# Attention with 32x32 transposes on VectorE and 32x32 context products on TensorE

## What was changed

Probabilities are turned on VectorE, in blocks of 32x32: the 32 queries of a block lie along the columns afterwards, and the 32 keys of a key block on the partitions of the same quadrant of queries. A context product is then 32 keys by 32 columns of v, for one quadrant `quad` of queries and one head `j`, over the same quadrant of all four tiles (128 columns). v of a group is projected with its columns on the partitions, turned on VectorE, stored to DRAM, and loaded four times, once to each quadrant of partitions (`vrep`). A key block `b` has 16 products, ordered by quadrant, then head; each quadrant has a PSUM bank of its own. The products of a head group run in three slots of the next group, and those of the last group in two parts behind the loop (tiles 0 to 2 of its order, then the last). Two steps are a slot: the scores of a slot are four plain f32 products of 32 rows each (two halves of the keys, two heads), from `qpair` and `kpair`, which ScalarE writes with the bias straight from PSUM. Splits of Wq, Wk, Wv and Wo go to ScalarE and GpSimd. The order of the tiles differs in each group, with five rows of turned probabilities.

```diff
-                    mm = pe.matmul(out, qst[a % 2][:, j, t * P:(t + 1) * P], kst[a % 2][:, j, cols], start=True, stop=True)
+                wait_if(pe, max_done, 2 * k)
                 for half in range(2):
+                    for head in range(2):
+                        rows = slice((2 * half + head) * DH, (2 * half + head + 1) * DH)
+                        mm = pe.matmul(ps_s[head][:, half * CH:(half + 1) * CH], qpair[a % 2][rows, j // 2, t * P:(t + 1) * P],
+                                       kpair[a % 2][rows, j // 2, :], start=True, stop=True)
...
-            def turn(s):
-                pe.wait_ge(exp_done, s + 1)
-                for half in range(2):
-                    wait_if(pe, pT_out[half], s)
-                    for m in range(NK // 2):
-                        kt = half * (NK // 2) + m
-                        tr = pe.transpose(ps_pT[half][:, m * P:(m + 1) * P], row[s % RING][:, kt * P:(kt + 1) * P], ident[:])
-                    tr.then_inc(pT_ready, 1)
...
-                for kt in tiles:
-                    for j in range(GH):
-                        mm = pe.matmul(ps_ctx[j * DH:(j + 1) * DH, 0:P], vst[:, kt, cols], probT[w % 2][:, j, kt, :],
-                                       start=(kt == 0), stop=(kt == NK - 1))
+            def burst(n, lo, hi):
+                a, tiles = PARTS[n]
...
+                cols = slice(tiles[0] * DH, (tiles[-1] + 1) * DH)
+                for b in range(lo, hi):
+                    for quad in range(GH):
+                        for j in range(GH):
+                            out = ps_b[j * DH:(j + 1) * DH, quad, cols] if n < NG else bank[quad][j * DH:(j + 1) * DH, 0:DH]
+                            mm = pe.matmul(out, vrep[quad * DH:(quad + 1) * DH, j, b, :],
+                                           turned(a, tiles, j, b, quad), start=(b == 0), stop=(b == NB - 1))
...
+            for k in range(SLOTS):
+                a, i = divmod(k, GSLOTS)
+                if a and i == 0:
+                    turn_rb(a - 1)
+                if a and i in BURST_AT:
+                    burst(a - 1, *BURST_AT[i])
+                for _ in range(MM_AT.get(k, 0)):
...
+                    project(n, m, m + 1)
+                    done += 1
+                if k + 1 < SLOTS:
+                    scores(k + 1)
...
+            burst(NG - 1, 0, NB)
+            burst(NG, 0, NB // 4)
...
+            burst(NG, NB // 4, NB)
...
+            def turn(s):
+                a, t, j = step_of(s)
+                dve.wait_ge(exp_done, s + 1)
+                if s % (GH * NT) == GH:
+                    wait_if(dve, pv_done, a)
+                dve.transpose(pT[:, ROW_OF[a][t], j, :], row[s % RING][:]).then_inc(pT_done, 1)
...
+            for k in range(SLOTS):
+                a, i = divmod(k, GSLOTS)
...
+                softmax_in(2 * k)
+                softmax_in(2 * k + 1)
+                if a and i == 3:
+                    finish_context(a - 1)
+                if k:
+                    turn(2 * k - 2)
+                    turn(2 * k - 1)
```

More of the change, by code:

```diff
@@ L42 @@
 NK = S // P
+NB = S // DH
 UNITS = NG * NT
 STEPS = UNITS * GH
+SLOTS = STEPS // 2
+GSLOTS = SLOTS // NG
 HALF = D // 2
 TERMS = 3
-KR = TERMS * DH
+PROJ_MM = TERMS * KT
 RING = 9
[L49 to L52, removed]
+ROWS = 5
 EPS = 1e-5
@@ L82, in wait_if, with step_of, proj_ends @@
         eng.wait_ge(sem, value)
+def step_of(s):
+    un, j = divmod(s, GH)
+    a, i = divmod(un, NT)
+    return a, ORDER[a][i], j
+def proj_ends():
+    ends, done = {}, 0
+    for k in range(SLOTS):
+        for _ in range(MM_AT.get(k, 0)):
+            done += 1
+            if done % PROJ_MM == 0:
+                ends.setdefault(k, []).append(len(START_PROJ) + done // PROJ_MM - 1)
+    return ends
 class Memory:
@@ L129, in build_program @@
         at += width
-    freq, turns, bada, bq, bk, b1, g2, beta2 = (params[n] for n, _ in PARAMS)
+    freq, turns, bada, bq, bk, bv, b1, g2, beta2 = (params[n] for n, _ in PARAMS)
     stats2, mom2, rstd2 = (small[n] for n in ("stats2", "mom2", "rstd2"))
-    eps, negmax, rowsum, rinv, poison, rb, rbT = (small[n] for n in ("eps", "negmax", "rowsum", "rinv", "poison", "rb", "rbT"))
+    eps, negmax, rowsum, rinv, poison, rsel = (small[n] for n in ("eps", "negmax", "rowsum", "rinv", "poison", "rsel"))
@@ L135, in build_program @@
     at_xT, at_xF = mem.room(16 * KB), mem.room(16 * KB)
[L136 to L142, removed]
+    at_kq = [mem.room(8 * KB) for _ in range(2)]
@@ L145, in build_program @@
+    at_wraw, at_wpart = mem.room(4 * KB), mem.room(12 * KB)
+    at_vrep, at_row_ring = mem.room(16 * KB), mem.room(RING * 4 * KB)
+    at_maskneg, at_cn, at_rb = mem.room(8 * KB), mem.room(8 * KB), mem.room(4 * KB)
+    at_pT = mem.room(ROWS * 16 * KB)
     xT = [[put(at_xT + p * 8 * KB, f"xT{p}", [P, KT, CH], F32R) for p in range(2)],
           [put(at_xF + p * 8 * KB, f"xF{p}", [P, KT, CH], F32R) for p in range(2)]]
-    kst = [put(at_kst[r], f"kst{r}", [KR, GH, S], F32R) for r in range(2)]
@@ L148, in build_program @@
[L148 to L156, removed]
@@ L157, in build_program @@
-    vst = put(at_v, "vst", [P, NK, D])
+    kpair = [put(at, f"kpair{r}", [P, GH // 2, CH]) for r, at in enumerate(at_kq)]
+    qpair = [put(at + 4 * KB, f"qpair{r}", [P, GH // 2, OWN]) for r, at in enumerate(at_kq)]
+    w_of = [[put(at_wpart + (2 * m + p) * 2 * KB, f"wqkv{m}_{p}", [P, KT, P], F32R) for p in range(2)] for m in range(3)]
+    raw_of = [put(at_wraw + m * 2 * KB, f"wqkv_raw{m}", [P, KT, P]) for m in range(2)]
+    vrep = put(at_vrep, "vrep", [P, GH, NB, DH])
+    vscr = [nc.dram_tensor(f"vscr{a}", [GH, DH, NB * DH], F32, kind="Internal").ap() for a in range(NG)]
@@ L166, in build_program @@
[L166 to L173, removed]
@@ L185, in build_program @@
-    w_part = [[put(a + p * 4 * KB, f"w_part{r}_{p}", [P, 2, D], F32R) for p in range(2)]
[L186 to L190, removed]
+    vfull = put(at_cn + 6 * KB, "vfull", [P, CH])
@@ new lines, in build_program @@
+    vturn = [put(at_cn + 2 * KB, "vturn", [P, NC, CH]), put(at_wpart, "vturn_last", [P, NC, CH])]
+    rb, rbT = put(at_rb, "rb", [P, NT, P]), put(at_rb + 2 * KB, "rbT", [P, NT, P])
+    pT = put(at_pT, "pT", [P, ROWS, GH, S])
+    silu = put(at_pT, "silu", [P, KT, ADA_W])
+    xfull = [put(at_pT + (4 + 2 * r) * KB, f"xfull{r}", [P, CH]) for r in range(2)]
+    ada_row = put(at_pT + 8 * KB, "ada_row", [P, 2 * P])
+    xin = [put(at_pT + (16 + 8 * c) * KB, f"xin{c}", [P, NK // 2, D]) for c in range(2)]
@@ new lines, in build_program @@
+    ada = put(at_pT + 32 * KB, "ada", [P, KT, 2 * D])
+    mask8 = put(at_pT + 64 * KB, "mask8", [P, NT, S], U8)
+    wo_raw = put(at_kq[0], "wo_raw", [P, KT, D])
+    wo = [put(at_xF + p * 8 * KB, f"wo{p}", [P, KT, D], F32R) for p in range(2)]
+    bo, b2 = put(at_wraw, "bo", [P, D]), put(at_wraw + 2 * KB, "b2", [P, D])
+    cT = [[put(at_kq[1] + (2 * r + p) * 2 * KB, f"cT{r}_{p}", [P, KT, P], F32R) for p in range(2)] for r in range(2)]
+    x2 = put(at_row_ring, "x2", [P, NT, D])
+    out_sb = put(at_row_ring + 8 * KB, "out_sb", [P, NT, D])
@@ new lines, in build_program @@
+    at_row0, at_row1, at_row2, at_row3, at_row4 = (at_pT + r * 16 * KB for r in range(ROWS))
+    hT = [put(at_row2 + p * 8 * KB, f"hT{p}", [P, KT, OWN], F32R) for p in range(2)]
+    u = [[put(at_row1 + (2 * r + p) * 2 * KB, f"u{r}_{p}", [P, OWN], F32R) for p in range(2)] for r in range(NU)]
+    sig = [put(at_row4 + (4 + 2 * r) * KB, f"sig{r}", [P, OWN]) for r in range(2)]
+    uf = [put(at_row4 + (8 + 2 * r) * KB, f"uf{r}", [P, OWN]) for r in range(2)]
+    hn, hfull = put(at_row4 + 12 * KB, "hn", [P, D]), put(at_row4 + 14 * KB, "hfull", [P, KT, P])
@@ L193, in build_program @@
+    w_raw = [put(a, f"w_raw{r}", [P, 2, D]) for r, a in enumerate((at_wpart + 4 * KB, at_wpart + 8 * KB, at_wpart, at_row4))]
+    w_part = [[put(a + p * 4 * KB, f"w_part{r}_{p}", [P, 2, D], F32R) for p in range(2)]
+              for r, a in enumerate((at_row0, at_row0 + 8 * KB, at_row3, at_row3 + 8 * KB))]
     ps_s = [nc.alloc_psum_tensor(f"ps_s{r}", [P, S], F32) for r in range(2)]
-    ps_pT = [nc.alloc_psum_tensor(f"ps_pT{r}", [P, CH], F32) for r in range(2)]
-    ps_x, ps_ctx = (nc.alloc_psum_tensor(n, [P, CH], F32) for n in ("ps_x", "ps_ctx"))
@@ L250, in build_program @@
[L250 to L278, removed]
-        return [divmod(n, GH * NT) for n in range(count(max(s - 1, 0)), count(max(s, 0)))]
-    def proj_at(q, first):
-        i, at = divmod(q - first, PROJ_STEPS)
-        return i if at == 0 and 0 <= i < PROJ else None
-    def steps_of_unit(s, offset):
-        w = s // GH - offset
-        return w if 0 <= w < UNITS else None
@@ L302, in build_program @@
-    LAST_C_AT = STEPS + 7
+    ENDS = proj_ends()
+    PARTS = [(a, range(NT)) for a in range(NG - 1)] + [(NG - 1, range(NT - 1)), (NG - 1, range(NT - 1, NT))]
+    LATE = GSLOTS * (NG - 1)
+    SPLIT_WO_AT = {LATE + 2 + i: i for i in range(KT)}
     AHEAD = WRING - LAG + 1
```

(288 more changed lines are left out.)

604 lines of the change are left out of this document (173 added, 431 removed).

## What the kernel has to compute

```python
emb = silu(sin_emb(timestep)) @ W_ada + b_ada            # B=4, S=1024, D=512, F=2048
scale, shift = split(emb)
x = ln(src) * (1 + scale) + shift
q, k, v = (heads(x @ W + b) for W, b in ((Wq, bq), (Wk, bk), (Wv, bv)))   # 16 heads of 32
scores = q @ k.T / sqrt(32) + attention_bias             # bias is (4, 16, 1024, 1024)
scores = where(src_mask, -inf, scores)
ctx = softmax(scores) @ v
x = x + (ctx @ Wo + bo)
h = ln(x) * g2 + beta2
x = x + gelu2(h @ W1 + b1) @ W2 + b2                     # gelu2(t) = t * sigmoid(1.702 t)
out = rotate_pairs(x, theta, phi)
```

## The kernel as it stood

| of the profiled execution | before |
|---|---|
| time of the kernel, median of two runs | 413.11 us |
| span of the profiled core (core 6; cores 399.5 to 410.8 us) | 410.8 us |
| PE busy | 353.1 us (86%), 2571 instructions |
| PE weight loads | 278.5 us (68%) |
| DVE busy | 276.6 us (67%) |
| ACT busy | 210.3 us (51%) |
| POOL busy | 154.8 us (38%) |
| DMA | 68.87 MB, mean 168 GB/s |
| chain that ended last | PE 53%, DMA 22%, DVE 9%, issue 7%, DMA queue 5% |

### One profiled run, no edit

The page is one execution under the profiler, slowest core; times in us unless marked ns, Lnnn a source line. Parts: engine busy times, 40 slices in busy tenths (PEclk is TensorE's granted clock), DMA queues, the critical chain, the costliest instruction groups (busy, mean ns, idle before and its releaser), DMA issues.

```text
span 410.8 us, 6793 instructions; the slowest of 8 cores (399.5 to 410.8 us)
## 1 busy us (share of the span) xinstructions
PE 353.1 (86%) x2571; PEld 278.5 (68%) x2571; DVE 276.6 (67%) x481; ACT 210.3 (51%) x364; POOL 154.8 (38%) x82
## 2 busy tenths in 40 slices
PE   7697764999596899998989978677999999999992
PEld 7455553887374567776667766555779988888882
DVE  4597622288362968958779769899588456666447
ACT  3355601276362456765647757566685454554330
POOL 0055304704736645748754669476013000000000
PEclk9899895788766778888878889889899999999998
DMA  6993659347679565977587698992051033321002
GB/s 167 318 261 112 195 152 268 117 127 186 213 229 281 165 210 182 294 188 269 178 250 202 197 308 291 189 345 87 2 155 52 2 102 86 102 84 38 0 0 102
DMA packets 35823, 68.87 MB, mean 168 GB/s; under 512 B 2768, under 2 KB 15568, under 8 KB 35408
## 3 DMA queue, kind: packets, MB, share of 16 engines
q1 hardware_dynamic: 35792, 68.45, 55.3%
HBM read 61.10 MB, written 7.34 MB: 167 GB/s over the span
## 4 chain that ended last, share of the span: by engine, by line
PE 53%; DMA 22%; DVE 9%; issue 7%; SPq 5%; POOL 3%; ACT 2%; DVEq 0%; ACTq 0%
PE ps_s L670 11%; PE ps_pT L516 9%; DMA scr<-qk_part 8%; PE ps_s L507 6%; PE ps_ctx L537 5%; DMA row<-in_bias 5%; PE ps_pT L661 5%; PE ps_x L470 4%; DMA wv_raw<-in_Wv 3%; DMA kst<-scr 3%; DVE row L857 3%; PE ps_x L661 3%; POOL row L452 3%; DMA scr<-early_part 2%; PE ps_ctx L661 2%
## 5 line engine op out<-in xcount | busy, mean ns | idle before, releaser
L452 POOL TENSOR_TENSOR row<-row,maskneg 128x1024 f32<-128x1024 f32 x64 | 138.7, 2189 | 110.6 <-DMA row<-in_bias 110.6
L1114 ACT ACTIVATE row<-row,negmax 128x1024 f32<-128x1024 f32 x64 | 73.8, 1153 | 51.6 <-DVE negmax L857 51.5
L857 DVE CUSTOM_DVE_ANT_0 row<-ps_s,row 128x1024 f32<-128x1024 f32 x64 | 77.6, 1214 | 11.5 <-PE ps_s L507 10.0
L516 PE MATMUL ps_pT<-ident,row 128*128 128x128 f32 x512 | 79.9, 308 | 5.5 <-DVE probT L697 5.5
L516 PEld LDWEIGHTS ps_pT<-ident,row 128*128 128x128 f32 x512 | 70.9, 159 | 16.6 <-DVE probT L697 6.1
L507 PE MATMUL ps_s<-kst,qst 96*128 96x512 f32 x128 | 51.1, 487 | 33.3 <-DVE negmax L857 17.2
L697 ACT COPY probT<-ps_pT 128x512 f32<-128x512 f32 x80 | 45.6, 585 | 49.5 <-PE ps_pT L516 49.3
L507 PEld LDWEIGHTS ps_s<-kst,qst 96*128 96x128 f32 x128 | 25.0, 225 | 46.4 <-DVE negmax L857 22.9
L697 DVE COPY probT<-ps_pT 128x512 f32<-128x512 f32 x48 | 33.0, 688 | 27.0 <-PE ps_pT L516 26.7
L670 PE MATMUL ps_s<-w_part,u 128*128 128x512 f32 x192 | 45.9, 390 | 0.1
L537 PE MATMUL ps_ctx<-probT,vst 128*32 128x128 f32 x1024 | 45.5, 312 | 0.4 <-issue 0.4
(11 more groups left out here) (148 smaller groups left out, 441.3 us busy)
## 6 DMA issues: line engine op xcount, KB each, us to landing
row<-in_bias SPq DMA_DIRECT2D x64, 512.0 KB, 9.1
w_raw<-in_W SPq DMA_DIRECT2D x32, 256.0 KB, 3.2
scr<-qk_part SPq DMA_DIRECT2D x22, 256.0 KB
kst<-scr SPq DMA_DIRECT2D x8, 512.0 KB, 6.1
ada<-in_W_ada SPq DMA_DIRECT2D x4, 512.0 KB, 9.9
qst<-scr SPq DMA_DIRECT2D x4, 512.0 KB, 5.4
kst<-scr SPq DMA_DIRECT2D x8, 256.0 KB, 6.9
xin<-in_x SPq DMA_DIRECT2D x2, 512.0 KB, 6.3
```

The costliest lines, as they stand in the source:

```text
L452: pool.tensor_tensor(row[s % RING][:], row[s % RING][:], maskneg[:, (s // GH) % NT, :], ALU.add).then_inc(mask_added, 1)
L516: tr = pe.transpose(ps_pT[half][:, m * P:(m + 1) * P], row[s % RING][:, kt * P:(kt + 1) * P], ident[:])
L857: dve.tensor_tensor_reduce(row[s % RING][:], ps_s[s % 2][:], row[s % RING][:], -1.0, 3.0e38, ALU.add, ALU.min, negmax[:, s:s + 1]).then_in ...
L1114: act.activation(row[s % RING][:], row[s % RING][:], ACT.Exp, scale=-1.0, bias=negmax[:, s:s + 1], accum_out=rowsum[:, un % 2, j:j + 1]).t ...
```

## Timing with the edit

Change in run time: +22.0%.

| | before | after |
|---|---|---|
| time, median of two runs | 413.11 us | 503.57 us (502.17 to 504.97) |
| ratio to before, 95% interval | | 1.220 (1.211 to 1.228), slower |
| span of the profiled core | 410.8 us | 500.4 us |
| PE, DVE, ACT, POOL busy | 353.1, 276.6, 210.3, 154.8 us | 348.4, 266.0, 187.4, 174.4 us |
| PE matmul instructions, here called products (each with a weight load) | 2,571 | 6,283 |

Each f32 `pe.matmul` of a context product in the kernel is two products in the trace. A few executions fall into a slower state of the chip, with a lower granted clock on the cores of one die, and are left out of the times given here.

What follows compares the result with a forecast made beforehand. It took TensorE's queue and the softmax loop to bound the stretch before feed-forward: start at 50 us, then 40 + 150 + 54 = 244 us, feed-forward at 294 us, about 392 us in all. Forecast 394 us, range 368 to 434 us.

Steps and rivals of the forecast that it cites:

- The first scores come 18 us earlier, at 50 us: Start of the softmax loop: without the DMA chain through DRAM, first scores move from 67.64 us to an estimated 50 us.
- A VectorE transpose of 128x1024 costs like a softmax pass, 1,214 ns: Softmax loop: 64 VectorE transposes replace 79.9 us of TensorE transposes, each priced at 1,214 ns like a softmax pass.
- 5,120 product instructions: Context products: 1,024 instructions and 45.5 us before become 5,120, if every 32x32 f32 product is again two instructions.
- 20 ns for each, 20 us for a burst: Context products: 20 ns each with sixteen quadrants free, between 17 and 30 ns in the old trace; five bursts of 20 us.
- The rate of 30 ns: Context products keep their old 30 ns: adds 51 us, nearly all exposed, about 440 us; slower by over 2% had chance 0.27.
- A slot without products takes 5 us: Softmax loop: a slot of two steps is four passes, about 5 us; eight slots in the first group, five in later ones.
- 19 us for output and LayerNorm: Tail behind the loop: about 19 us for output and LayerNorm, within a tail of 54 us.
- The feed-forward part stays at 96 us: Feed-forward part behind the loop: takes 96 us and stays as it is, beginning at 294 us, 21 us earlier.
- the overlap that the forecast counted behind the loop: Tail behind the loop: two bursts of context products, less 5 us of overlap.

## Review

### Why the prediction was wrong

The forecast was 394 us (368 to 434), faster; the kernel took 503.6 us, 90.5 us slower than before.

**The main cause of the outcome** is the number of TensorE instructions. The context products went from 1,024 to 5,120, each with a weight load, and instructions reach TensorE in blocks of 256, one 16 KB packet each. Behind the loop, with the DMA share at 0.02 to 0.04, 128 products with their weight loads went through in 2.40 us, then none began until 1.3 to 1.5 us after the next packet had landed, so that blocks followed each other every 3.45 us at best. In the loop, with bias rows being loaded, they came later. With half of the product instructions, streaming as many columns, the kernel took 428.5 us, 75.1 us less. With a quarter of the columns and all the instructions it took 499.0 us. With 2 of 32 key blocks it took 384.9 us, so the other 4,800 products cost 118.7 us. The kernel before, with all of its context, took 410.9 us on that same chip.

Step by step:

- *The first scores come 18 us earlier, at 50 us, since no stores and loads through DRAM precede them.* Right: the first softmax pass began at 46.9 us instead of 68.9 us.
- *A VectorE transpose of 128x1024 costs like a softmax pass, 1,214 ns.* Right: 1,220 ns.
- *5,120 product instructions.* Right.
- *20 ns for each, 20 us for a burst.* Wrong, and this is the step that failed. It took the 17 ns at which 29 products began inside one half microsecond of the old kernel as a rate that lasts. Inside a block the size was right, 19 to 22 ns, but it lasts for 128 products. Behind the loop a product cost 28 ns (57.4 us for 2,048), 17 us over the forecast for the two bursts there. In the loop, with bias rows being loaded, it was worse: in one gap of 7.49 us the packet of instructions started 6.25 us after its run of products began instead of 1.0 us, and took 3.5 us instead of 0.9 to 1.4 us, with the DMA share at 0.99. The three bursts there, with their scores, took 37.1, 37.9 and 41.5 us (103.2 to 140.3, 176.7 to 214.7, 252.8 to 294.3), against 23 us forecast for each (20 us of products and 3 us of scores). A slot's eight score products took 2.02 us in the first burst, where the forecast had about 1 us, with the clock at 0.50. The rate of 30 ns that the forecast named as the way to the other side was close for the burst behind the loop, but its 440 us left out the later blocks under load, the waits for bias rows and v, and the longer end.
- *A slot without products takes 5 us.* True only where the bias rows are there: 4.55 us where v was loaded for the first head group alone. In the changed kernel the chain waits 14.80 and 16.55 us for bias rows behind the first two bursts in the loop and 17.40 us for v before the last. A wait of 14.2 us stood in the first head group too, at 73.85 us, behind the first load of v. Without the loads of v for the other three groups, 17.8 us of the time went; the wait in the first head group stayed.
- *Behind the products, 19 us for output and LayerNorm.* It took 26 us (374.0 to 400.1). TensorE came to it with its clock at 0.50: the first twelve output products took 4.76 us, the next twelve, with the clock risen to 1.00, 2.82 us.
- *The feed-forward part stays at 96 us.* It took 100 us.

The forecast let TensorE's work per slot run beside VectorE's, and had no term for DMA. Both were off on the same side: of the 110 us between forecast and result about 65 us are the bursts (48 us for the three in the loop, 17 us behind it), 11 us are output, LayerNorm and feed-forward, some 32 us are the slots without products (56, 36, 38 and 22 us against 40, 27, 27 and 27 us), and 5 us are the overlap that the forecast counted behind the loop, less 3 us for the earlier start. These shares are read from the stages of one trace; shown by runs are the 75.1, 118.7 and 17.8 us.

That the clock was at 0.50 in the bursts was not the main cause of their length: with a quarter of the columns the work inside a block took 1.55 us instead of 2.40 us at that same clock, and the time stayed within 5 us. With the products of a key block ordered by head, then quadrant, the kernel took 498.1 us, which is not told apart from the changed kernel; its first burst ran at a mean granted clock of 0.73 instead of 0.55, and took 36.4 us instead of 37.1 us.

### What to carry to other kernels

Count instructions before splitting products: a long stretch of TensorE products was fed here in blocks of 256 instructions, every 3.45 us at best, so a product with its weight load cost at least 27 ns on average with 128, 96 or 32 columns, and more while DMA was busy. A rate read from a short window of the old trace says what the engine can do with instructions that are already there; the sustained rate needs a run longer than a block. Where such a stretch cannot be avoided, fewer products with more columns each are worth more than smaller ones: here half as many with twice the columns took 75.1 us off.

### What the runs showed of the hardware

- Products on different 32x32 parts of the array overlapped. A 32x32 f32 product with 128 columns took 413 ns (median) at a granted clock of 0.50, and 128 of them began within 2.7 us, one every 21 ns; with 32 columns they took 1.55 us for 128, one every 12 ns. The Trainium skill, page "TensorEngine Tiling (Array Packing)", section "Instruction Overhead", states about 60 cycles of overhead for each product, which would be an estimated 50 ns at 1.2 GHz. Products of 32 columns began every 12 ns here: the overhead, if it is there, overlaps between tiles.
- The clock granted to TensorE stood at 0.50, its level of 1.2 GHz, in the whole of the bursts behind the loop and in most of the time of those in it (means of 0.55, 0.67 and 0.55), although products were begun without pause for 2 to 3 us at a time. In the kernel before it was at 1.00 for the last products of the context.
- Instruction packets took 0.9 to 1.4 us each with the DMA share at 0.02 to 0.04, and started 1.0 to 1.1 us after their run of products began. In the loop one took 3.5 us and started 6.25 us after, with the DMA share at 0.99.
